# Whole float32 layers for block 0, weights split one turn later, and row sums of blocks 1 to 6 transposed and reduced on VectorE, in a two-layer graph network on one core

## The chip, the core and the metric

One core of a Trainium2 chip runs one launch. TensorE multiplies, VectorE and ScalarE work elementwise, GpSimd makes constants and issues stores, and SyncE issues the loads; each runs its own list of instructions in order, and they wait for each other through semaphores. The metric is device microseconds (us) of one execution.

## The reference, cut to what matters

`adj` is 4096x4096 with non-negative float32 entries, `x` and `x2` are 4096x128. Everything is float32.

```
def conv(x, eps, W, b):                       # three layers, D = 128
    ax = adj @ x
    h = ax + (1 + eps) * ax
    for i in range(3):
        h = relu(h @ W[i].T + b[i])
    return h
merged = concat(conv(x, eps1, W1, b1), conv(x2, eps2, W2, b2))
x = layernorm(x + merged @ Wm.T + bm)         # over the 128 features
d = sum(adj, axis=1) ** -0.5                  # the degrees
A = d[:, None] * adj * d[None, :]
x = layernorm(x + relu(A @ x @ W))
```

## The kernel before, in words

Rows and columns of `adj` are cut into 8 blocks of 512. A unit is 512 rows by 256 columns of `adj`, stored transposed: 128 partitions by 1024 columns, two halves of 512. The first sweep has eight turns. Turn g takes the 16 units of row block g, beginning at column block g and going round. For each unit, SyncE loads it into one of 7 raw slots; ScalarE writes a high half in the reduced type fp32r (`a_hi`, L365); VectorE writes what is left (`a_lo`, L524) into one of 4 split slots, which TensorE frees. A product is three fp32r matmuls of 128x512, high by high, low by high, high by low (L865 to L867). Each half unit is multiplied by `x` and by `x2` into two sum banks, and by the finished hidden rows `hs` of column block b where b < g, for the second sweep (`ah`).

While turn g runs, the row block before it, m = g - 1, goes through the network in steps put between the units by hand (`TURN_PE`, `TURN_ACT`, `TURN_DVE`; TensorE's numbers count half units). ScalarE takes the two sums out of PSUM (`sums_out`, L380), TensorE does three layers for both branches (`layer`), ScalarE the relus (`relus`), TensorE the merge (L899), VectorE the layernorm and the split of the result (`h_normalise`, `h_high`, `h_low`, in unit 13). In blocks 0 to 6 a layer is a product of split operands: the weights are split once (`split_weights`, at the end of turn 0), ScalarE writes the hidden values twice (`hid_hi` and `hid`), VectorE makes the low halves (`sums_low` L585, `hidden_low` L592). In block 7 a layer is one float32 product of the unsplit operands (`last_layer`, L890), which TensorE runs as two instructions.

The degrees are row sums. VectorE adds the units of a turn up in `rowacc` (`accumulate`, L541, L538), folds the two halves into `rowsum` (L544), and TensorE multiplies each of the four 128-column parts of it, as weights, by a column of ones (`degree`, L872), so that the sum over partitions comes out with rows on partitions. VectorE copies it (`degree_value`, L597) and takes the inverse root (`degree`). The merge later writes the same PSUM bank.

After turn 7 a second sweep multiplies what is left of `adj` by `hs`; it and the tail (L900 on) are not changed, save for the names of counters.

Of the kernel before, what the change touches and what calls it, by code (L numbers as in the profile page):

```python
# [5 lines left out]
ALU = mybir.AluOpType  # L6
# [108 lines left out]
for k in range(N1):  # L115
# [7 lines left out]
TURN_DVE = {"sums_low": 2, "low0": 4, "low1": 6, "bm": 8, "degree_value": 9, "degree": 10, "add": 12, "stats": 12,  # L123
            "moments": 12, "root": 13, "norm": 13}
LAST_PE = {"degree": 0, "layer0": 4, "layer1": 7, "layer2": 10, "merge": 13}
LAST_ACT = {"sums": 5, "relu0": 9, "degree_sqrt": 9, "relu1": 10, "relu2": 10, "sqrt": 14}
# [24 lines left out]
def build(nc, adj, x1, x2, weights, biases, eps, bm, out):  # L151
    from contextlib import ExitStack

    with ExitStack() as ctx:
# [41 lines left out]

        rowsum = part[:, 0:BLOCK]

# [27 lines left out]
        s_mlp = sem("layer_done")  # L226
        s_deg = sem("degree_done")
        s_dinv = sem("dinv_ready")
        s_mix = sem("mix_done")
# [49 lines left out]
        def acc_count(k):  # L279
            return (k // UPB) * ACC_STEPS + k % UPB + 1  # L280

# [49 lines left out]
        @block.gpsimd  # L331
        def _(pool):
            pool.memset(ones[:, :], 1.0)
            pool.memset(hid[0][:, :], 0.0).then_inc(s_ones, 1)
            for p in range(NB - 1):
                pool.wait_ge(s_fin, p + 1)
                pool.dma_start(out[ROWS2[p]], cols(res, ROWS2[p])).then_inc(s_out_pool, 16)
            pool.wait_ge(s_out_pool, 16 * (NB - 1))

        @block.scalar  # L340
        def _(act):
# [35 lines left out]
            def sums_out(m):  # L377
                act.wait_ge(s_used, IN_A[(m + 1) * UPB - 1] + 1)
                for br in range(2):
                    nc.scalar.activation(hid_hi[br] if m < NB - 1 else hid[br][:, :], sum_bank[m % 2][br][:, :],  # L380
                                         ACT.Identity, scale=gain[:, br:br + 1]).then_inc(s_hid, 1)

            def relus(m, l):
                for br in range(2):
                    act.wait_ge(s_mlp, m * MLP_STEPS + (2 * l + br + 1))
                    c = B_LAYER[br][l]
                    if m < NB - 1 and l < LAYERS - 1:
                        nc.scalar.activation(hid_hi[br], mlp_bank[br][:, :], ACT.Relu,  # L388
                                             bias=bias[:, c:c + 1]).then_inc(s_hid, 1)
                    nc.scalar.activation(hid[br][:, :], mlp_bank[br][:, :], ACT.Relu,  # L390
                                         bias=bias[:, c:c + 1]).then_inc(s_hid, 1)
# [29 lines left out]
            for g in range(NB):  # L421
                for v in range(UPB):
# [5 lines left out]
                    if g == 0:  # L428
                        if v == 1:
                            x_high(2)  # L430
                        if 0 < v < 2 * NB - 2:
                            x_high(v + 2)
                        if v == UPB - 1:
                            split_weights()
                            act.wait_ge(s_gain, 1)
                        continue
                    if v == TURN_ACT["sums"]:
                        sums_out(g - 1)
                        if g >= 2:
                            save_part(g - 1)  # L440
# [61 lines left out]
        def _(dve):  # L502
# [30 lines left out]
            def accumulate(k):  # L533
                g, v = k // UPB, k % UPB
                if v == 0:
                    if g > 0:
                        dve.wait_ge(s_acc, g * ACC_STEPS)
# [44 lines left out]
            def sums_low(m):  # L582
                for br in range(2):
                    dve.wait_ge(s_hid, m * HID_STEPS + br + 1)
                    nc.vector.scalar_tensor_tensor(out=hid_lo[br], in0=sum_bank[m % 2][br][:, :],  # L585
                                                   scalar=gain[:, br:br + 1], in1=hid_hi[br].bitcast(F32),
                                                   op0=ALU.mult, op1=ALU.subtract).then_inc(s_hid_lo, 1)

            def hidden_low(m, l):
                for br in range(2):  # L590
                    dve.wait_ge(s_hid, m * HID_STEPS + 2 + 4 * l + 2 * br + 2)
# [78 lines left out]
            for g in range(NB):  # L670
                for v in range(UPB):
# [188 lines left out]
        def _(pe):  # L860
# [8 lines left out]
            def degree(m):  # L869
                pe.wait_ge(s_acc, (m + 1) * ACC_STEPS)  # L870
                for t in range(JT):
                    mm = nc.tensor.matmul(mix_bank[:, t:t + 1], rowsum[:, t * P:(t + 1) * P], ones[:, :],  # L872
                                          start=True, stop=True)
                mm.then_inc(s_deg, 1)

            def layer(m, l):
                for br in range(2):
                    c = slice(W_LAYER[br][l], W_LAYER[br][l] + D)
                    pe.wait_ge(s_hid, m * HID_STEPS + (br + 1 if l == 0 else 2 + 4 * (l - 1) + 2 * br + 2))
                    nc.tensor.matmul(mlp_bank[br][:, :], w_hi[:, c], hid_hi[br], start=True, stop=False)  # L880
                    nc.tensor.matmul(mlp_bank[br][:, :], w_lo[:, c], hid_hi[br], start=False, stop=False)  # L881
                    pe.wait_ge(s_hid_lo, m * HID_LO_STEPS + 2 * l + br + 1)
                    nc.tensor.matmul(mlp_bank[br][:, :], w_hi[:, c], hid_lo[br], start=False, stop=True)\  # L883
                      .then_inc(s_mlp, 1)

            def last_layer(l):
                for br in range(2):
                    pe.wait_ge(s_hid, (NB - 1) * HID_STEPS + (2 * l + br + 1))
                    c = W_LAYER[br][l]
# [3 lines left out]
            def merge(m):  # L893
                pe.wait_ge(s_hid, m * HID_STEPS + (HID_STEPS if m < NB - 1 else HID_LAST))

# [8 lines left out]
            def extra(x):  # L904
                i, b, u = x
                if x == EXTRA[4][0]:

                    pe.wait_ge(s_hid, (NB - 2) * HID_STEPS + 2)
                    pe.wait_ge(s_hid_lo, (NB - 2) * HID_LO_STEPS + 2)
                pe.wait_ge(s_h, b + 1)  # L910
# [10 lines left out]
            for g in range(NB):  # L921
                for v, (b, u) in enumerate(TURN[g]):
# [11 lines left out]
                    for half in range(UT):  # L934
# [16 lines left out]
                        if h == TURN_PE["layer0"]:  # L951
                            if g == 1:
                                pe.wait_ge(s_w_lo, 1)
                            layer(g - 1, 0)
                        if h == TURN_PE["layer1"]:
                            layer(g - 1, 1)
                        if h == TURN_PE["layer2"]:
                            layer(g - 1, 2)
                        if h == TURN_PE["degree"]:
# [33 lines left out]
            for m, (i, b, u) in enumerate(UNITS2[:FIRST_OF[ROWS2[-1]]]):  # L993
                j0 = b * JT + u * UT
                if m == FIRST_OF[i] and i > 0:
# [3 lines left out]
                    elif i == 2:  # L999
                        pe.wait_ge(s_hid, (NB - 1) * HID_STEPS + 2)  # L1000
                    else:
# [3 lines left out]
                for half in range(UT):  # L1005
# [7 lines left out]
                    if h == LAST_PE["layer0"]:  # L1013
                        last_layer(0)
                    if h == LAST_PE["layer1"]:
                        last_layer(1)
                    if h == LAST_PE["layer2"]:
                        last_layer(2)
                    if h == LAST_PE["merge"]:
# [15 lines left out]

            pe.wait_ge(s_hid, (NB - 1) * HID_STEPS + HID_LAST)
            for m in range(FIRST_OF[ROWS2[-1]], N2):
# [51 lines left out]
```

## Time and profile before

| | |
|---|---|
| median of three runs | 609.82 us (609.09 to 611.29) |
| the profiled execution | 610.26 us; its span, first to last instruction, 608.4 us |
| TensorE matmul busy | 594.6 us, 98% of the span, 2752 instructions |
| VectorE busy | 499.7 us, 82%, 801 instructions |
| ScalarE busy | 299.4 us, 49% |
| GpSimd busy | 4.7 us |

In the profile PE is TensorE, DVE is VectorE, ACT is ScalarE, POOL is GpSimd and SP is SyncE; L865 is line 865 of the kernel. A busy TensorE is not one at its peak, since its matmuls are pipelined and overlap: the distance from one start to the next says what each costs. Turn 1 runs from about 53 to 109 us, turn 2 to 165 us, the first sweep ends near 490 us.

### The profile page before, as it was taken

How to read it: one execution, taken by the hardware profiler on the slowest of the kernel's cores; microseconds unless marked ns; L12 is line 12 of the kernel's file. 1: busy time of each engine (PE TensorE's matmuls, PEld its weight loads, DVE VectorE, ACT ScalarE, POOL GpSimd, SP SyncE). 2: the span in 40 equal slices, each digit the busy share in tenths (PEclk: the TensorE clock that was granted, in tenths of full speed). 3: DMA queues.
4: the chain of work that ended last, by engine and by line, in shares of the span. 5: the costliest groups of instructions: out<-in, count | busy, mean ns of one | idle time of the engine just before them, and what ended most of it. 6: DMA issues, size and time to landing. Idle time of an engine off the chain costs nothing.

```text
span 608.4 us, 7492 instructions
## 1 busy us (share of the span) xinstructions
PE 594.6 (98%) x2752; PEld 491.6 (81%) x2752; DVE 499.7 (82%) x801; ACT 299.4 (49%) x406; POOL 4.7 (1%) x13
## 2 busy tenths in 40 slices
PE   8999999999999999999999999999999999999994
PEld 4787887888888888888888888888888877888893
DVE  4999999989798959785968596677476965999997
ACT  5745643553363245324532272225454255778885
POOL 0000000000000000000000000000000000000001
PEclk9999999999999999999999999999999999999997
DMA  8865774554454326433543453343474646899962
GB/s 312 318 243 179 238 228 137 189 164 148 138 173 161 124 98 193 153 105 103 181 132 103 138 163 114 104 138 107 143 260 148 207 157 199 297 382 346 341 232 88
DMA packets 32997, 112.31 MB, mean 185 GB/s; under 512 B 3968, under 2 KB 4864, under 8 KB 32960
## 3 DMA queue, kind: packets, MB, share of 16 engines
q1 hardware_dynamic: 32112, 109.73, 53.6%
q0 software_dynamic: 560, 1.84, 0.8%
q8 instruction: 22, 0.36, 0.3%
q10 hardware_dynamic: 288, 0.26, 0.2%
q14 instruction: 15, 0.12, 0.1%
HBM read 109.71 MB, written 2.10 MB: 184 GB/s over the span
## 4 chain that ended last, share of the span: by engine, by line
PE 76%; DVE 17%; DMA 3%; issue 2%; SPq 1%; ACT 1%; DVEq 0%; ACTq 0%
PE sum L865 17%; PE sum L867 17%; PE sum L866 17%; PE ah L865 5%; PE ah L867 5%; PE ah L866 5%; DVE a_lo L524 5%; DVE rowacc L541 5%; PE mix L899 2%; DMA part<-x 2%; DVE x_lo L524 1%; PE mlp L880 1%; PE mlp L883 1%; PE mlp L881 1%; DMA raw<-adj 1%
## 5 line engine op out<-in xcount | busy, mean ns | idle before, releaser
L365 ACT ACTIVATE a_hi<-raw 128x1024 fp32r<-128x1024 f32 x155 | 163.2, 1061 | 205.9 <-PE ah L867 138.9
L524 DVE TENSOR_TENSOR a_lo<-raw,a_hi 128x1024 fp32r<-128x1024 f32 x155 | 188.7, 1222 | 72.0 <-ACT a_hi L365 71.5
L865 PE MATMUL sum<-a_hi,x_hi 128*128 128x512 f32 x512 | 202.1, 395 | 2.9 <-DVE a_lo L524 2.9
L866 PE MATMUL sum<-a_lo,x_hi 128*128 128x512 f32 x512 | 199.7, 390 | 0.0
L867 PE MATMUL sum<-a_hi,x_lo 128*128 128x512 f32 x512 | 199.6, 390 | 0.0
L541 DVE TENSOR_TENSOR rowacc<-rowacc,raw 128x1024 f32<-128x1024 f32 x120 | 146.3, 1219 | 0.1
L865 PEld LDWEIGHTS sum<-a_hi,x_hi 128*128 128x128 f32 x512 | 96.3, 188 | 24.7 <-issue 3.4
L867 PEld LDWEIGHTS sum<-a_hi,x_lo 128*128 128x128 f32 x512 | 96.2, 188 | 20.3
L866 PEld LDWEIGHTS sum<-a_lo,x_hi 128*128 128x128 f32 x512 | 96.4, 188 | 19.8 <-issue 0.4
L524 DVE TENSOR_TENSOR x_lo<-raw,x_hi 128x1024 fp32r<-128x1024 f32 x44 | 52.4, 1216 | 5.2 <-ACT x_hi L365 5.2
L365 ACT ACTIVATE x_hi<-raw 128x1024 fp32r<-128x1024 f32 x44 | 44.9, 1056 | 12.6 <-PE ah L867 6.8
L865 PE MATMUL ah<-a_hi,hs_hi 128*128 128x512 f32 x124 | 48.4, 390 | 0.0
L867 PE MATMUL ah<-a_hi,hs_lo 128*128 128x512 f32 x124 | 48.3, 390 | 0.0
L866 PE MATMUL ah<-a_lo,hs_hi 128*128 128x512 f32 x124 | 48.3, 389 | 0.0
L390 ACT ACTIVATE hid<-mlp,bias 128x512 f32<-128x512 f32 x48 | 32.8, 688 | 17.8 <-PE mlp L883 15.3
L867 PEld LDWEIGHTS ah<-a_hi,hs_lo 128*128 128x128 f32 x124 | 23.3, 188 | 4.9
L866 PEld LDWEIGHTS ah<-a_lo,hs_hi 128*128 128x128 f32 x124 | 23.3, 188 | 4.8
L865 PEld LDWEIGHTS ah<-a_hi,hs_hi 128*128 128x128 f32 x124 | 23.3, 188 | 4.8
L388 ACT ACTIVATE hs_hi<-mlp,bias 128x512 fp32r<-128x512 f32 x28 | 19.1, 682 | 4.9 <-PE mlp L883 4.9
L585 DVE SCALAR_TENSOR_TENSOR hs_lo<-sum,gain,hs_hi 128x512 fp32r<-128x512 f32 x14 | 9.9, 747 | 12.1 <-ACT hs_hi L380 12.1
L865 PE MATMUL sum<-x_hi,hs_hi 128*128 128x512 f32 x44 | 18.8, 426 | 0.0
L592 DVE TENSOR_TENSOR hs_lo<-hid,hs_hi 128x512 fp32r<-128x512 f32 x28 | 18.0, 687 | 0.0
(111 smaller groups left out, 558.7 us busy)
## 6 DMA issues: line engine op xcount, KB each, us to landing
raw<-adj SPq DMA_DIRECT2D x199, 512.0 KB, 3.8
res<-x SPq DMA_DIRECT2D x7, 256.0 KB, 5.2
part<-x SPq DMA_DIRECT2D x7, 256.0 KB, 7.2
out<-res POOLq DMA_DIRECT2D x7, 256.0 KB, 2.3
wts<-weights SPq DMA_DIRECT2D x1, 576.0 KB, 5.2
raw<-adj SPq DMA_DIRECT2D x2, 256.0 KB, 3.5
out<-res SPq DMA_DIRECT2D x2, 128.0 KB, 1.7
res<-x ACTq DMA_DIRECT2D x1, 128.0 KB, 3.4
```

The lines of the kernel that those rows point to most:

```text
L365: nc.scalar.activation(hi[:, c], slot(n), ACT.Copy).then_inc(s_hi, 1)
L388: nc.scalar.activation(hid_hi[br], mlp_bank[br][:, :], ACT.Relu, bias=bias[:, c:c + 1]).then_inc(s_hid, 1)
L390: nc.scalar.activation(hid[br][:, :], mlp_bank[br][:, :], ACT.Relu, bias=bias[:, c:c + 1]).then_inc(s_hid, 1)
L524: nc.vector.tensor_tensor(lo[:, c], slot(n), hi[:, c].bitcast(F32), ALU.subtract).then_inc(s_lo, 1)
L541: nc.vector.tensor_tensor(rowacc[:, :], rowacc[:, :], slot(AT[k]), ALU.add).then_inc(s_acc, 1)
L585: nc.vector.scalar_tensor_tensor(out=hid_lo[br], in0=sum_bank[m % 2][br][:, :], scalar=gain[:, br:br + 1], in1=hid_hi[br].bitcast(F32), op ...
L592: nc.vector.tensor_tensor(hid_lo[br], hid[br][:, :], hid_hi[br].bitcast(F32), ALU.subtract).then_inc(s_hid_lo, 1)
L865: nc.tensor.matmul(acc[:, :], w_hi[:, wc], hi[:, ac], start=first, stop=False)
L866: nc.tensor.matmul(acc[:, :], w_hi[:, wc], lo[:, ac], start=False, stop=False)
L867: return nc.tensor.matmul(acc[:, :], w_lo[:, wc], hi[:, ac], start=False, stop=last)
L880: nc.tensor.matmul(mlp_bank[br][:, :], w_hi[:, c], hid_hi[br], start=True, stop=False)
L899: mm = nc.tensor.matmul(mix_bank[:, t * D:(t + 1) * D], hid[br][:, t * P:(t + 1) * P], wts[:, W_MERGE[br]:W_MERGE[br] + D], start=(br == 0 ...
```

## The change

Block 0's layers become whole float32 products, as those of block 7 are (`SPLIT_LAYERS` are blocks 1 to 6); block 0 then needs no high and low halves of its hidden values, so ScalarE and VectorE leave them out. The split of the weights moves from the end of turn 0 to units 8 (ScalarE) and 9 (VectorE) of turn 1. For blocks 1 to 6 VectorE transposes the row sums in blocks of 32x32 and adds them over 32 columns, which gives 128x16 numbers; one TensorE product with a 0/1 matrix `same_row`, which has ones where two partitions are equal modulo 32, adds them over partitions, and four copies of 32 partitions each pick the degrees out. GpSimd makes the matrix after block 0's degree. All of this lies in the unused part of `part`, and `rowsum` moves into `rowacc`.

```diff
-HID_STEPS = 2 + 4 * (LAYERS - 1) + 2
-HID_LAST = 2 * (LAYERS + 1)
+WEIGHTS_AT = 8
+SPLIT_LAYERS = range(1, NB - 1)
+HID_STEPS = [2 + 4 * (LAYERS - 1) + 2 if m in SPLIT_LAYERS else 2 * (LAYERS + 1) for m in range(NB)]
-ACC_STEPS = UPB + 1
+DEGREE_FAST = range(1, NB - 1)
+ACC_STEPS = [UPB + 3 if g in DEGREE_FAST else UPB + 1 for g in range(NB)]
+QUAD = 32
...
-        rowsum = part[:, 0:BLOCK]
+        rowsum = [part[:, 0:BLOCK] if g == 0 else rowacc[:, 0:BLOCK] for g in range(NB)]
+        turned = rowacc[:, BLOCK:UNIT]
+        quad_sums = part[:, 0:BLOCK // QUAD]
+        same_row = part[:, P:2 * P]
...
         # GpSimd
+            pool.wait_ge(s_deg, 1)
+            pool.memset(same_row, 0.0).then_inc(s_same, 1)
+            for d in range(7):
+                pool.wait_ge(s_same, d + 1)
+                pool.affine_select(out=same_row, in_=same_row, pattern=[[-1, P]], base=QUAD * (3 - d),
+                                   channel_multiplier=1, compare_op=ALU.not_equal, fill=1.0).then_inc(s_same, 1)
...
         # ScalarE
-                    nc.scalar.activation(hid_hi[br] if m < NB - 1 else hid[br][:, :], sum_bank[m % 2][br][:, :],
+                    nc.scalar.activation(hid_hi[br] if m in SPLIT_LAYERS else hid[br][:, :], sum_bank[m % 2][br][:, :],
...
-                    if m < NB - 1 and l < LAYERS - 1:
+                    if m in SPLIT_LAYERS and l < LAYERS - 1:
...
-                            split_weights()
                             act.wait_ge(s_gain, 1)
                         continue
+                    if g == 1 and v == WEIGHTS_AT:
+                        split_weights()
...
         # VectorE, accumulate
-                    nc.vector.tensor_tensor(rowsum, rowacc[:, 0:BLOCK], rowacc[:, BLOCK:UNIT],
-                                            ALU.add).then_inc(s_acc, 1)
+                    nc.vector.tensor_tensor(rowsum[g], rowacc[:, 0:BLOCK], turned, ALU.add).then_inc(s_acc, 1)
+                    if g in DEGREE_FAST:
+                        dve.wait_ge(s_acc, acc_count(k) + 1)
+                        nc.vector.transpose(turned, rowsum[g]).then_inc(s_acc, 1)
+                        dve.wait_ge(s_acc, acc_count(k) + 2)
+                        dve.wait_ge(s_xp, x_count(0))
+                        dve.wait_ge(s_deg, g)
+                        nc.vector.tensor_reduce(quad_sums, turned.rearrange("p (b k) -> p b k", k=QUAD),
+                                                mybir.AxisListType.X, ALU.add).then_inc(s_acc, 1)
...
         # VectorE, degree_value
-                nc.vector.tensor_copy(value[0], mix_bank[:, 0:JT]).then_inc(s_root[0], 1)
+                if m not in DEGREE_FAST:
+                    nc.vector.tensor_copy(value[0], mix_bank[:, 0:JT]).then_inc(s_root[0], 1)
+                    return
+                for a in range(P // QUAD):
+                    rows_a = slice(a * QUAD, (a + 1) * QUAD)
+                    ins = nc.vector.tensor_copy(value[0][rows_a, :], mix_bank[rows_a, a:BLOCK // QUAD:P // QUAD])
+                ins.then_inc(s_root[0], 1)
...
         # VectorE, turns
-                    if g > 0 and v == TURN_DVE["sums_low"]:
+                    if g - 1 in SPLIT_LAYERS and v == TURN_DVE["sums_low"]:
                         sums_low(g - 1)
-                    if g > 0 and v == TURN_DVE["low0"]:
+                    if g - 1 in SPLIT_LAYERS and v == TURN_DVE["low0"]:
                         hidden_low(g - 1, 0)
...
-                        if v == UPB - 1:
-                            split_weights()
                         continue
-                    if v == TURN_DVE["low1"]:
+                    if g == 1 and v == WEIGHTS_AT + 1:
+                        split_weights()
+                    if v == TURN_DVE["low1"] and g - 1 in SPLIT_LAYERS:
                         hidden_low(g - 1, 1)
...
         # TensorE
-                pe.wait_ge(s_acc, (m + 1) * ACC_STEPS)
+                pe.wait_ge(s_acc, sum(ACC_STEPS[:m + 1]))
+                if m in DEGREE_FAST:
+                    if m == DEGREE_FAST[0]:
+                        pe.wait_ge(s_same, 8)
+                    nc.tensor.matmul(mix_bank[:, 0:BLOCK // QUAD], same_row, quad_sums, start=True, stop=True)\
+                      .then_inc(s_deg, 1)
+                    return
...
-            def last_layer(l):
+            def whole_layer(m, l):
...
                         if h == TURN_PE["layer0"]:
                             if g == 1:
+                                pe.wait_ge(s_w, 64)
+                            if g == SPLIT_LAYERS[0] + 1:
                                 pe.wait_ge(s_w_lo, 1)
-                            layer(g - 1, 0)
+                            (layer if g - 1 in SPLIT_LAYERS else whole_layer)(g - 1, 0)
```

## Rows read from the trace of the kernel before

**Rows 1.** Waits of TensorE, whole span: who waited for whom, total us, times, longest.
```profile
PE sum L865 <- DVE a_lo L524: 2.9, 3, 1.3
...
PE mlp L883 <- DVE hs_lo L585: 0.9, 1, 0.9
```

**Rows 2.** Timeline of TensorE in turn 1: start, duration; the layers.
```profile
56.17 0.39 PE L880 MATMUL mlp<-hs_hi,w_hi 128*128 128x512 f32 x1
...
58.72 0.39 PE L865 MATMUL sum<-a_hi,x_hi 128*128 128x512 f32 x1
...
65.54 0.39 PE L880 MATMUL mlp<-hs_hi,w_hi 128*128 128x512 f32 x1
...
66.90 0.39 PE L865 MATMUL sum<-a_hi,x_hi 128*128 128x512 f32 x1
...
73.70 0.39 PE L880 MATMUL mlp<-hs_hi,w_hi 128*128 128x512 f32 x1
...
75.38 0.40 PE L865 MATMUL sum<-a_hi,x_hi 128*128 128x512 f32 x1
```

**Rows 3.** Waits of VectorE from 24 to 102 us.
```profile
DVE a_lo L524 <- ACT a_hi L365: 0.6, 1, 0.6
```

**Rows 4.** Timeline of TensorE at unit 14 of turn 1.
```profile
99.69 0.39 PE L867 MATMUL sum<-a_hi,x_lo 128*128 128x512 f32 x1
101.04 0.50 PE L865 MATMUL sum<-a_hi,x_hi 128*128 128x512 f32 x1 [0.97 <-DVE a_lo L524]
101.38 0.40 PE L866 MATMUL sum<-a_lo,x_hi 128*128 128x512 f32 x1
```

**Rows 5.** Timeline of TensorE at block 7's first whole layer.
```profile
500.12 1.88 PE L890 MATMUL mlp<-hid,wts 128*128 128x512 f32 x4
...
502.07 0.40 PE L866 MATMUL sum<-x_lo,hs_hi 128*128 128x512 f32 x1
```

**Rows 6.** Timeline of ScalarE at block 0's sums.
```profile
54.90 1.25 ACT L380 ACTIVATE hs_hi<-sum,gain 128x512 fp32r<-128x512 f32 x2
```

**Rows 7.** Timeline of VectorE in turn 1.
```profile
56.89 1.41 DVE L585 SCALAR_TENSOR_TENSOR hs_lo<-sum,gain,hs_hi 128x512 fp32r<-128x512 f32 x2
58.21 2.48 DVE L541 TENSOR_TENSOR rowacc<-rowacc,raw 128x1024 f32<-128x1024 f32 x2
...
64.21 1.29 DVE L592 TENSOR_TENSOR hs_lo<-hid,hs_hi 128x512 fp32r<-128x512 f32 x2
65.41 2.48 DVE L541 TENSOR_TENSOR rowacc<-rowacc,raw 128x1024 f32<-128x1024 f32 x2
...
99.77 1.22 DVE L524 TENSOR_TENSOR a_lo<-raw,a_hi 128x1024 fp32r<-128x1024 f32 x1
```

**Rows 8.** Timeline of TensorE at block 1's degree.
```profile
132.45 0.95 PE L872 MATMUL mix<-ones,part 128*128 128x1 f32 x8
...
133.58 0.40 PE L866 MATMUL sum<-a_lo,x_hi 128*128 128x512 f32 x1
```

**Rows 9.** Groups of instructions on VectorE: count, busy us, mean ns, idle before.
```profile
L544 DVE TENSOR_TENSOR part<-rowacc 128x512 f32<-128x512 f32 x8 | 5.5, 692 | 0.3
...
L597 DVE COPY root<-mix 128x4 f32<-128x4 f32 x8 | 1.3, 157 | 1.7 <-PE mix L872 1.7
```

**Rows 10.** Timelines, first unit of turns 2 and 4: VectorE's low half, TensorE's start.
```profile
105.03 1.22 DVE L524 TENSOR_TENSOR a_lo<-raw,a_hi 128x1024 fp32r<-128x1024 f32 x1
...
109.33 0.39 PE L865 MATMUL sum<-a_hi,x_hi 128*128 128x512 f32 x1
...
212.75 1.23 DVE L524 TENSOR_TENSOR a_lo<-raw,a_hi 128x1024 fp32r<-128x1024 f32 x1 [0.59 <-ACT a_hi L365]
...
223.64 0.39 PE L865 MATMUL sum<-a_hi,x_hi 128*128 128x512 f32 x1
```

**Rows 11.** Groups of instructions on GpSimd.
```profile
L334 POOL MEMSET hid<- 128x512 f32 x1 | 0.5, 524 | 0.0
...
L1082 POOL MEMSET const-float32-0.0<- 128x1 f32 x1 | 0.1, 98 | 0.2 <-issue 0.2
```

More of the change, by code:

```diff
@@ L227, in build @@
         s_deg = sem("degree_done")
+        s_same = sem("same_row_ready")
         s_dinv = sem("dinv_ready")
@@ L279, in acc_count, with hid_count, hid_lo_count @@
         def acc_count(k):
-            return (k // UPB) * ACC_STEPS + k % UPB + 1
+            return sum(ACC_STEPS[:k // UPB]) + k % UPB + 1
+        def hid_count(m):
+            return sum(HID_STEPS[:m])
+        def hid_lo_count(m):
+            return HID_LO_STEPS * (m - SPLIT_LAYERS[0])
         def x_count(b):
@@ L536, in accumulate @@
                     if g > 0:
-                        dve.wait_ge(s_acc, g * ACC_STEPS)
+                        dve.wait_ge(s_acc, sum(ACC_STEPS[:g]))
                     nc.vector.tensor_copy(rowacc[:, :], slot(AT[k])).then_inc(s_acc, 1)
@@ L583, in sums_low @@
                 for br in range(2):
-                    dve.wait_ge(s_hid, m * HID_STEPS + br + 1)
+                    dve.wait_ge(s_hid, hid_count(m) + br + 1)
                     nc.vector.scalar_tensor_tensor(out=hid_lo[br], in0=sum_bank[m % 2][br][:, :],
@@ L590, in hidden_low @@
                 for br in range(2):
-                    dve.wait_ge(s_hid, m * HID_STEPS + 2 + 4 * l + 2 * br + 2)
+                    dve.wait_ge(s_hid, hid_count(m) + 2 + 4 * l + 2 * br + 2)
                     nc.vector.tensor_tensor(hid_lo[br], hid[br][:, :], hid_hi[br].bitcast(F32),
@@ L869, in degree @@
             def degree(m):
-                pe.wait_ge(s_acc, (m + 1) * ACC_STEPS)
+                pe.wait_ge(s_acc, sum(ACC_STEPS[:m + 1]))
[5 more added lines that the diff above has]
+                    return
                 for t in range(JT):
-                    mm = nc.tensor.matmul(mix_bank[:, t:t + 1], rowsum[:, t * P:(t + 1) * P], ones[:, :],
+                    mm = nc.tensor.matmul(mix_bank[:, t:t + 1], rowsum[m][:, t * P:(t + 1) * P], ones[:, :],
                                           start=True, stop=True)
@@ L893, in merge @@
             def merge(m):
-                pe.wait_ge(s_hid, m * HID_STEPS + (HID_STEPS if m < NB - 1 else HID_LAST))
+                pe.wait_ge(s_hid, hid_count(m) + HID_STEPS[m])
                 pe.wait_ge(s_root[0], 2 * m * ROOT_STEPS + 1)
@@ L906, in extra @@
                 if x == EXTRA[4][0]:
-                    pe.wait_ge(s_hid, (NB - 2) * HID_STEPS + 2)
-                    pe.wait_ge(s_hid_lo, (NB - 2) * HID_LO_STEPS + 2)
+                    pe.wait_ge(s_hid, hid_count(NB - 2) + 2)
+                    pe.wait_ge(s_hid_lo, hid_lo_count(NB - 2) + 2)
                 pe.wait_ge(s_h, b + 1)
@@ L952, in _ @@
                             if g == 1:
+                                pe.wait_ge(s_w, 64)
+                            if g == SPLIT_LAYERS[0] + 1:
                                 pe.wait_ge(s_w_lo, 1)
-                            layer(g - 1, 0)
+                            (layer if g - 1 in SPLIT_LAYERS else whole_layer)(g - 1, 0)
                         if h == TURN_PE["layer1"]:
-                            layer(g - 1, 1)
+                            (layer if g - 1 in SPLIT_LAYERS else whole_layer)(g - 1, 1)
                         if h == TURN_PE["layer2"]:
-                            layer(g - 1, 2)
+                            (layer if g - 1 in SPLIT_LAYERS else whole_layer)(g - 1, 2)
                         if h == TURN_PE["degree"]:
@@ L999, in _ @@
                     elif i == 2:
-                        pe.wait_ge(s_hid, (NB - 1) * HID_STEPS + 2)
+                        pe.wait_ge(s_hid, hid_count(NB - 1) + 2)
                     else:
@@ L1013, in _ @@
                     if h == LAST_PE["layer0"]:
-                        last_layer(0)
+                        whole_layer(NB - 1, 0)
                     if h == LAST_PE["layer1"]:
-                        last_layer(1)
+                        whole_layer(NB - 1, 1)
                     if h == LAST_PE["layer2"]:
-                        last_layer(2)
+                        whole_layer(NB - 1, 2)
                     if h == LAST_PE["merge"]:
@@ L1034, in last_unit @@
                 return mm
-            pe.wait_ge(s_hid, (NB - 1) * HID_STEPS + HID_LAST)
+            pe.wait_ge(s_hid, hid_count(NB - 1) + HID_STEPS[NB - 1])
             for m in range(FIRST_OF[ROWS2[-1]], N2):
```

6 lines of the change are left out of this document (3 added, 3 removed).

## The prediction, made before the changed kernel ran

> **What bounds the kernel.** I read the page's busy times first (the table above): TensorE stands first by far. That alone proves little, since matmuls overlap, so I read next who TensorE waited for: in all of its 608.4 us two kinds of waits before the tail count, 2.9 us for the low half of a unit and 0.9 us for the low half of a hidden layer, both made by VectorE [rows 1]. In the timeline the matmuls of 512 columns start 0.227 us apart wherever nothing disturbs them: six of them take 1.36 us, from 65.54 to 66.90 [rows 2]. Asked for 102 to 590 us, the list of TensorE's waits is empty. So from the middle of turn 1 to the tail the time is the sum of what TensorE issues. An instruction less there is time gained one for one; a VectorE instruction more costs nothing while its result comes before TensorE asks for it.
>
> Turn 1 is the exception. VectorE waited for others only once, 0.6 us, between 24 and 102 us [rows 3], so there it is full, and three times TensorE stands still for it: in layer 0 of block 0 (56.17 to 58.72 is 2.55 us for six matmuls of 1.36), in layer 2 (73.70 to 75.38, 1.68) [rows 2], and at unit 14 of the turn: three starts that would be two spacings (0.45) apart, 99.69 to 101.38, are 1.69 apart, a loss of 1.24 [rows 4].
>
> **Block 0's layers as whole products.** Removed: 18 matmuls in turn 1, 5.59 us with their stalls (2.55 + 1.36 + 1.68). Added: six whole float32 products. The trace has the same step for block 7: four instructions for two products, 500.12 to 502.07 with one ordinary spacing in it, so 1.95 - 0.23 = 1.72 us [rows 5]. Three layers: 5.16. TensorE gains 0.43 us. Without the stalls the exchange would lose 3 x 0.36 = 1.08 us; that is the low end of this term. The new products wait for ScalarE's outputs only: the two sums were written from 54.90 us on, both within 1.25 us [rows 6], and TensorE needs the first at 56.17, the second 0.86 later; I take no wait. ScalarE loses four activations of the turn, and it is not the bound. The new wait for the weights costs nothing: the old split, at the end of turn 0, waited for the same transfer.
>
> **VectorE in turn 1.** Removed: three pairs of low halves. From start to next start they hold the engine 58.21 - 56.89 = 1.32 us, 65.41 - 64.21 = 1.20, and 1.20 again in the third pair, of the same form [rows 7]: 3.72 us. The split of the weights (one ScalarE instruction, and one of VectorE of 768 columns, under the 1.22 us of 1024 [rows 7]; no DMA) moves from the end of turn 0 to units 8 and 9 of turn 1. It stays ahead of unit 14, so it gives nothing there; behind it in VectorE's queue stand the degree steps and units 10 on. TensorE first needs its result in turn 2. So the low half of unit 14 ends at 99.77 + 1.22 - 3.72 = 97.3 [rows 7]. TensorE, without its stall, would ask for it at 99.69 + 0.23 = 99.92, and 0.43 earlier by the layers: 99.49. That leaves 2.2 us of lead where 1.1 was missing, so the whole 1.24 us stall goes. Part of the 3.72 may be lost in waiting for free split slots (VectorE can lead by four units); up to 2 us of that is covered.
>
> **Degrees of blocks 1 to 6.** Removed on TensorE in turns 2 to 7: eight instructions each (four products in two passes). Their cost is 133.58 - 132.45 less one spacing: 1.13 - 0.23 = 0.90 us [rows 8], and the other five read 0.90 to 0.91 too. Inside the group they start about 0.11 apart although they move one column: each has its own weight load. Added: one product in two passes with 16 columns, so two loads instead of eight. Six starts of 0.112 fewer: 0.90 - 0.67 = 0.23 us. Bounds: at least nothing (0), at most a pair at a layer product's rate, 2 x 0.43 = 0.86. I take 0.23, since 16 columns are far nearer to 1 than to 512 and the load sets the pace. Six blocks: 6 x 0.67 = 4.0 us gained, bounds 0.3 and 5.4.
>
> VectorE gets the transpose and the reduction of 128x512, which the trace doesn't show. Nearest row: an elementwise instruction of that size, 0.69 us [rows 9]; both wait on the one before, about 0.08 us more each: 1.55. Below, half of that; above, I let the transpose be four times as dear, 2.8 us, 3.7 together. The degree becomes four copies of 32 partitions for one of 0.16 us [rows 9]: at most 0.5 more. What hides it: in turn 2 the first unit's low half ends at 106.25 and TensorE takes it up at 109.33, 3.1 us later [rows 10]; after the change VectorE is some 3.4 us earlier there and TensorE 1.7, so 4.8 - 1.55 = 3.2 remain, and 1.1 even with the dear transpose. By turn 4 the lead is 223.64 - 213.98 = 9.7 [rows 10]. The new waits are old by then: the reduction waits for the degree of the block before, made in the seventh unit of its turn, and TensorE asks for the reduction in the seventh unit of the next, behind which its other matmuls stand. The rowsums now lie in the accumulator itself, which the next turn's first copy overwrites; that copy follows the reduction on VectorE anyway. The Trainium skill ("Vector Engine (DVE) Microarchitecture Reference", 3.8) gives the 32x32 transpose one element per cycle per lane; no row here shows it, and the estimate from that would equal the 0.69 taken.
>
> **The matrix of ones on GpSimd.** One memset and seven selects, after block 0's degree (79 us), so in the crowded turn. Two memsets price the engine: 0.52 us for 512 elements, 0.10 for one [rows 11]. Eight instructions at 128 elements are 1.6 us by interpolation, at most 4.2 at 0.52 each. TensorE needs the matrix at 132 us [rows 8]; the stores queued behind it belong to the last part of the kernel. Its cover is 50 us: nothing.
>
> **Sum.** 0.43 + 1.24 + 4.0 = 5.7 us. The profiled execution took 610.26 us (span 608.4 and 1.86 around it): 604.6. The median of the runs, 609.82, lies 0.44 below it: 604.1. The tail is unchanged and starts earlier by the sum; its transfers are released by the same engines and move with it.
>
> **Rivals.** *The port.* The selects read and write SBUF beside VectorE's two-input subtractions. If each held VectorE for its length, unit 14 would come up to 4.2 us later against a lead of 2.2: TensorE loses up to 2.0 again, a gain of 3.7, 606.1. For it: the work falls in the turn where VectorE is full [rows 3]. Against: the interpolated 1.6 us fits in the lead. The Trainium skill ("SBUF — State Buffer", "SBUF: two separate sides") says that GpSimd and a VectorE instruction with two SBUF inputs take a shared port pair from each other for a whole instruction when the GpSimd one reads SBUF; no run here shows it yet. Chance 0.12.
>
> *The short product isn't short.* If 16 columns cost a whole pair of 0.43, the degree gains 0.3 in all; with the 1.67 of turn 1 that is 2.0 us, 607.9, at the edge of what can be told from no change. Against: one column at 0.11. Chance 0.06, and 0.04 that the layers wait for ScalarE and turn 1 gives nothing either (609.5).
>
> *The short product is free.* Then 6 x 0.90 + 1.67 = 7.1: 602.8. Chance 0.06.
>
> *VectorE becomes the bound (slower).* It decides where a turn's added work passes its lead: over 9.7 us a turn from turn 4 on. To lose the 5.7 and 1.8 more, each of the six turns must stall about 1.3 us, 11 us of new work for the 1.55 priced, so a transpose near 10 us, fourteen times an elementwise pass. The time would be about 612. For it: the operation isn't in the trace. Chance 0.03.
>
> **Numbers.** My forecast: 604.1, chance 0.69; its own range is 602.8 to 605.6 (runs spread 609.09 to 611.29, and the product's price is uncertain). With the port and the free product, the range is 602.3 to 607.0. Under 0.3% (1.8 us) is about what a measurement of this kernel can't tell from no change. Faster by more: 0.69 + 0.12 + 0.06 and half of the long product's 0.06, so 0.90. Within: the other half and 0.04, so 0.07. Slower 0.03.
>
> **What will show it.** Right: TensorE's waits hold nothing of the hidden low halves nor of unit 14; block 0's layers are three groups of four instructions of 1.72 us; each degree of blocks 1 to 6 is two instructions with the next matmul but one 0.46 us on instead of 1.13; no new waits of TensorE after 102 us; VectorE's busy time falls 3.7 in turn 1 and rises 10 to 13 later. Wrong: a wait at unit 14 with GpSimd's selects just ahead of it; a wait for the sums in layer 0; spacings of 0.43 in the degree; TensorE waiting for a low half at the head of turn 2.

## The result and the profile after

The changed kernel takes 603.85 us (603.46 to 604.59, four runs) against 609.84 for the kernel before (609.09 to 611.29, four runs): a ratio of 0.9902, with a 95% interval of 0.9889 to 0.9914. The profiled execution took 603.75 us, its span is 602.0. Two later series of the same kernel gave 604.16 against 610.13 and 604.38 against 609.92, so the gain is 5.5 to 6.0 us.

The page's first part, the busy times, reads so after the change:

```profile
span 602.0 us, 7453 instructions
...
PE 589.5 (98%) x2710; PEld 486.0 (81%) x2710; DVE 507.5 (84%) x825; ACT 297.4 (49%) x402; POOL 10.9 (2%) x21
```

TensorE issues 42 matmuls fewer and VectorE is busy 7.8 us longer. TensorE's waits over the whole span, in answer to [rows 1]:

```profile
PE sum L1037 <- DVE hid L783: 2.4, 2, 1.7
PE sum L905 <- DVE a_lo L551: 2.0, 2, 1.5
PE mix L965 <- POOL hid L352: 1.4, 1, 1.4
```

The wait for the low half of a hidden layer is gone. The two for a unit's low half now both lie before 21 us, outside the change, and the L1037 wait lies in the tail. Between 102 and 585 us the list is empty, as it was.

Three stretches of TensorE's timeline (start, duration, line, tiles, count): layer 0 of block 0 with what follows it, unit 14 of turn 1, and the degree of block 1. They answer to [rows 2], [rows 4] and [rows 8].

```profile
55.12 0.39 PE L907 MATMUL sum<-a_hi,x_lo 128*128 128x512 f32 x1
55.35 1.88 PE L936 MATMUL mlp<-hid,wts 128*128 128x512 f32 x4
56.67 0.79 PE L905 MATMUL sum<-a_hi,x_hi 128*128 128x512 f32 x1
57.30 0.40 PE L906 MATMUL sum<-a_lo,x_hi 128*128 128x512 f32 x1
...
98.54 0.39 PE L907 MATMUL sum<-a_hi,x_lo 128*128 128x512 f32 x1
98.77 0.39 PE L905 MATMUL sum<-a_hi,x_hi 128*128 128x512 f32 x1
98.99 0.39 PE L906 MATMUL sum<-a_lo,x_hi 128*128 128x512 f32 x1
...
129.82 0.39 PE L907 MATMUL sum<-a_hi,x_lo 128*128 128x512 f32 x1
130.05 0.29 PE L914 MATMUL mix<-part 128*128 128x16 f32 x2
130.18 0.48 PE L905 MATMUL sum<-a_hi,x_hi 128*128 128x512 f32 x1
130.50 0.40 PE L906 MATMUL sum<-a_lo,x_hi 128*128 128x512 f32 x1
```

Layer 0 starts one spacing after the matmul ahead of it, so it waits for nothing; from 55.35 to 57.30 is 1.95, less one spacing 1.72 us, and layers 1 and 2 read the same. Unit 14 starts at 98.77, 0.23 after its neighbour: no stall. The degree runs from 130.05 to 130.50, 0.45, less one spacing 0.22 us, and 0.22 in all six blocks, where eight instructions took 0.90 or 0.91.

VectorE's groups for the new work (operation, tiles, count, then busy us and mean ns of one, then idle time ahead), which the trace of before could only bound:

```profile
L574 DVE STREAM_TRANSPOSE rowacc<-rowacc 128x512 f32<-128x512 f32 x6 | 4.3, 712 | 0.2
L578 DVE TENSOR_REDUCE part<-rowacc 128x16 f32<-128x512 f32 x6 | 4.1, 686 | 0.2
...
L636 DVE COPY root<-mix 32x4 f32<-32x4 f32 x24 | 3.8, 157 | 0.6 <-PE mix L914 0.4
```

From the starts of TensorE's instructions I made a ledger, before and after, in us. Each stretch runs from the first matmul of one unit to that of another.

| stretch | before | after | difference |
|---|---|---|---|
| start of the span to turn 1 | 53.45 | 52.63 | -0.82 |
| turn 1, units 0 to 7 (the layers) | 25.48 | 25.15 | -0.33 |
| units 7 to 13 | 18.26 | 18.26 | 0 |
| unit 13 to turn 2 (the stall) | 12.14 | 10.88 | -1.26 |
| turn 2 to the last unit of turn 7 (six degrees) | 382.36 | 378.12 | -4.24 |
| from there to the last matmul | 106.22 | 106.20 | -0.02 |
| last matmul to the end | 10.49 | 10.72 | +0.23 |

The sum is -6.44, the difference of the spans (608.40 and 601.96). The first line lies ahead of every changed instruction of TensorE. Two later traces of the changed kernel started turn 1 at 52.74 and 53.40, so 0.82 is a start that varies from run to run. The change itself gives 0.33 + 1.26 + 4.24 = 5.83, of which the tail gives 0.23 back (TensorE's first wait there grew from 0.49 to 0.70; the two later traces have 10.72 and 10.71 in the last line too, and why is not shown).

### The profile page after: what moved, and what is told of

It reads as the page before. It is cut to its first block, busy times and chain, and to the rows that moved or that the text cites. A ratio compares the mean times of both kernels' runs of the same rounds, so it can differ in the third digit from the quotient of the medians.

```text
span 602.0 us, 7453 instructions
## 1 busy us (share of the span) xinstructions
PE 589.5 (98%) x2710; PEld 486.0 (81%) x2710; DVE 507.5 (84%) x825; ACT 297.4 (49%) x402; POOL 10.9 (2%) x21
## 4 chain that ended last, share of the span: by engine, by line
PE 81%; DVE 11%; issue 3%; DMA 2%; SPq 1%; ACT 1%; DVEq 0%
PE sum L905 20%; PE sum L906 20%; PE sum L907 20%; PE ah L905 4%; PE ah L907 4%; PE ah L906 4%; DVE x_lo L551 4%; PE mix L945 2%; DVE a_lo L551 2%; PE mlp L936 2%; PE mlp L927 1%; PE mlp L926 1%; PE mlp L929 1%; DMA part<-x 1%; DMA raw<-adj 1%
## 5 line engine op out<-in xcount | busy, mean ns | idle before, releaser
L414 ACT ACTIVATE hs_hi<-mlp,bias 128x512 fp32r<-128x512 f32 x24 | 16.4, 684 | 4.6 <-PE mlp L929 4.6
L619 DVE SCALAR_TENSOR_TENSOR hs_lo<-sum,gain,hs_hi 128x512 fp32r<-128x512 f32 x12 | 8.5, 747 | 12.1 <-ACT hs_hi L406 12.1
L907 PE MATMUL sum<-x_hi,hs_lo 128*128 128x512 f32 x44 | 17.2, 390 | 0.0
```

The lines of the kernel that those rows point to most:

```text
L907: return nc.tensor.matmul(acc[:, :], w_lo[:, wc], hi[:, ac], start=False, stop=last)
```

## Experiments

Eleven runs followed, of nine edited kernels and twice of the changed one, in three series with the kernel before beside them (medians 609.57, 610.13, 609.92). Edits are against the changed kernel; `...` marks what is left out of them. VectorE's lead at a unit is the time from the end of its low half to TensorE's first use of it.

### One half of the change at a time

The degrees alone: block 0's layers are split again, and the weights are split where they were.

```diff
-SPLIT_LAYERS = range(1, NB - 1)
+SPLIT_LAYERS = range(0, NB - 1)
...
+                            split_weights()
...
-                    if g == 1 and v == WEIGHTS_AT:
-                        split_weights()
...
```

> The degree product alone: block 0 keeps its split layers and the weights are split at the end of turn 0, as before. Theory (TensorE's list of instructions sets the time): each of six degrees costs TensorE 0.22 us instead of 0.90, 0.68 to 0.70 gained six times, 4.2 us, so 0.993 of the time before (about 605.7), and the three stalls of turn 1 stay, 1.2 us in layer 0, 0.3 in layer 2 and 1.2 at unit 14, the last one a little longer for the selects on GpSimd. Rival (the gain is VectorE's relief in turn 1): under 1 us gained, 0.998 or more.

Measured: 606.65 us, ratio 0.9954 [0.994, 0.9967], 0.9 more than expected. From turn 2 to turn 7 TensorE needs 378.18, 4.18 less than before: the degree term is confirmed by itself. But units 0 to 7 of turn 1 took 25.71 (0.23 more than before) and unit 14 stalled longer. TensorE's timeline there; the bracket is the idle time and who ended it:

```profile
99.16 0.39 PE L906 MATMUL sum<-a_hi,x_lo 128*128 128x512 f32 x1
101.01 0.50 PE L904 MATMUL sum<-a_hi,x_hi 128*128 128x512 f32 x1 [1.47 <-DVE a_lo L550]
101.34 0.39 PE L905 MATMUL sum<-a_lo,x_hi 128*128 128x512 f32 x1
```

99.16 to 101.34 is 2.18 where two spacings are 0.45: 1.73 lost, against 1.24 before [rows 4]. TensorE had begun turn 1 0.76 us earlier than before, yet unit 14 begins at 101.01 against 101.04: VectorE sets that time, and an early start of TensorE is swallowed there. VectorE's first low half of the turn had also ended earlier, at 51.91 against 52.43, but beside the selects it lost 0.5 again (see "The port").

The layers alone: every degree is made with ones, `rowsum` lies in `part`, GpSimd makes no matrix.

```diff
-DEGREE_FAST = range(1, NB - 1)
+DEGREE_FAST = range(0)
...
-        rowsum = [part[:, 0:BLOCK] if g == 0 else rowacc[:, 0:BLOCK] for g in range(NB)]
+        rowsum = [part[:, 0:BLOCK] for g in range(NB)]
...
-            pool.memset(same_row, 0.0).then_inc(s_same, 1)
...
```

> Block 0's whole layers and the later split of the weights alone; all degrees are made as before and GpSimd makes no matrix. Theory: 0.43 us from the layers and 1.24 from the stall at unit 14, 1.7 us, so 0.997 of the time before (about 608.2); unit 14's low half comes about 2.0 us ahead of its use (1.58 in the changed kernel, and 0.4 more without the selects). Rival (the degree is cheap to leave alone and VectorE's relief carries the gain): 4 us or more gained, 0.993.

Measured: 608.39 us, ratio 0.9978 [0.997, 0.9987]. Units 0 to 7 took 25.32, the step from unit 13 to 14 2.72 as in the changed kernel, turns 2 to 7 382.36 as before. VectorE's lead at unit 14 was 1.64 us, less than the 2.0 expected, without any work of GpSimd. The selects are not free for that. VectorE's low halves of units 9 and 14, without selects (this kernel) and with them (the changed kernel):

```profile
77.19 1.22 DVE L545 TENSOR_TENSOR a_lo<-raw,a_hi 128x1024 fp32r<-128x1024 f32 x1
...
96.61 1.22 DVE L545 TENSOR_TENSOR a_lo<-raw,a_hi 128x1024 fp32r<-128x1024 f32 x1
```

```profile
76.07 1.23 DVE L551 TENSOR_TENSOR a_lo<-raw,a_hi 128x1024 fp32r<-128x1024 f32 x1
...
95.97 1.22 DVE L551 TENSOR_TENSOR a_lo<-raw,a_hi 128x1024 fp32r<-128x1024 f32 x1
```

The same work takes 19.42 us without selects and 19.90 with them: 0.48 of the lead goes to the selects. Here VectorE came to unit 9 with a smaller lead (5.65 against 6.07), which hides that at unit 14.

The two halves give 2.9 and 1.2 us by their medians, together 4.1, and the whole change 5.5 to 6.0. By the ledger from turn 1 on they give 3.45 and 1.42, together 4.87 of the 5.83. Of the 0.96 that is missing, 0.73 lies in turn 1 of the degrees alone (0.23 and 0.50), where TensorE still waits for VectorE, and 0.17 in the layers alone (25.32 against 25.15).

### Where the weights are split

```diff
+                            split_weights()
...
-                    if g == 1 and v == WEIGHTS_AT:
-                        split_weights()
...
```

Both engines split them at the end of turn 0 again.

> The changed kernel with the weights split at the end of turn 0 again, the rest as changed. Theory: VectorE has 1.7 us of lead at the first unit of turn 1 and needs 0.87 more there, and the same work is then missing before unit 14, so TensorE waits nowhere new: the changed kernel's time, 603.9 within 1 us. Rival (the move of the split pays): TensorE stalls at the head of turn 1 or in layer 0, 0.9 us or more is lost, 604.8 or more.

Measured: 604.29 us, ratio 0.9916 [0.9903, 0.9928], every stretch from turn 1 to turn 7 as in the changed kernel. The lead at unit 14 is 1.81. The move is worth nothing by itself.

### The port

Three times as many selects, in the same place (the later ones fill what is filled already):

```diff
-            for d in range(7):
-                pool.wait_ge(s_same, d + 1)
+            for n in range(21):
+                d = n % 7
+                pool.wait_ge(s_same, n + 1)
...
-                        pe.wait_ge(s_same, 8)
+                        pe.wait_ge(s_same, 22)
```

> The changed kernel with the seven selects on GpSimd made three times over, 21 in turn 1. Theory: a select stretches VectorE's work by about 0.06 us (0.43 for seven) and mostly waits itself; 14 more cost VectorE 0.9 us of the 1.58 us lead at unit 14: no stall, 603.9 within 1 us. Rival (each holds VectorE for its own length of 0.30 us or more): 4.2 us or more on VectorE, the lead is passed and TensorE loses 2.6 us or more, 606.5 or more.

Measured: 604.59 us, ratio 0.9914 [0.9902, 0.9927]; turn 1 stretch for stretch as in the changed kernel. GpSimd's group of this kernel:

```profile
L360 POOL TENSOR_SCALAR_AFFINE_SELECT part<-part 128x128 f32<-128x128 f32 x21 | 13.5, 641 | 3.1 <-POOL part L356 0.2
```

13.5 us of selects took 0.55 us from the lead (1.58 to 1.03; 0.06 of it was missing at unit 9 already), less than the 0.9 expected, and nothing from the time. In the changed kernel the selects cost TensorE nothing.

They do cost something where VectorE has no lead. To see that, I took the degrees alone (first experiment) and let GpSimd begin only when turn 1's row sums were done:

```diff
-            pool.wait_ge(s_deg, 1)
+            pool.wait_ge(s_acc, sum(ACC_STEPS[:2]))
```

> The degree product alone, as in the first experiment, with GpSimd's matrix made after the row sums of block 1 instead of in turn 1. Theory (the selects stretched VectorE by 0.43 us or somewhat more in the turn where it is full, and TensorE's stall at unit 14 by as much): that stall is back at 1.2 to 1.3 us against 1.74 in the first experiment, so some 0.5 us less, and 0.994 to 0.995 of the time before. Rival (that stall grew because TensorE began turn 1 earlier in that run): 1.7 us or more again wherever turn 1 begins at 52.7 us.

Measured: 606.11 us, ratio 0.9946 [0.9933, 0.9959]. TensorE's timeline at unit 14 and at layer 0 of turn 2:

```profile
99.10 0.39 PE L906 MATMUL sum<-a_hi,x_lo 128*128 128x512 f32 x1
100.48 0.50 PE L904 MATMUL sum<-a_hi,x_hi 128*128 128x512 f32 x1 [0.99 <-DVE a_lo L550]
100.81 0.39 PE L905 MATMUL sum<-a_lo,x_hi 128*128 128x512 f32 x1
...
111.73 0.39 PE L926 MATMUL mlp<-hs_hi,w_lo 128*128 128x512 f32 x1
112.25 0.50 PE L928 MATMUL mlp<-hs_lo,w_hi 128*128 128x512 f32 x1
112.59 0.40 PE L925 MATMUL mlp<-hs_hi,w_hi 128*128 128x512 f32 x1
```

At unit 14 now 1.26 is lost (1.71 less 0.45), 0.47 less than with the selects beside it. Turn 1 began later here (53.28 against 52.69), so the rival's own test was not met. But TensorE came to unit 13 at 96.66 in the first experiment and at 96.60 here, and VectorE's first low half of turn 1 ended within 0.05 us in the two kernels (51.91 and 51.86), so this is the selects' price at VectorE, as the 0.48 above. The gain is given back in turn 2: the selects now run from 106.52 to 112.56, and layer 0 loses 0.41 (111.73 to 112.59 is 0.86 for two spacings). The two profiled executions agree (605.82 and 605.78), and the two intervals overlap. So the selects cost half a microsecond in both places where VectorE was late, and moving them only moved it. That a shared port is the cause is argued and not shown by this.

### How much lead there is

Six more VectorE instructions of 256 columns between the low halves of units 11 and 12 of turn 1 (their results are not used):

```diff
+                    if g == 1 and v == 11:
+                        for n in range(6):
+                            if n > 0:
+                                dve.wait_ge(s_more, n)
+                            nc.vector.tensor_tensor(part[:, 2 * P:4 * P], wts[:, 0:2 * P], wts[:, 2 * P:4 * P], ALU.add).then_inc(s_more, 1)
...
```

> The changed kernel with six more VectorE instructions of 0.42 us, 2.5 us in all, put in before the units 12 to 14 of turn 1; their result is not used. Theory (turn 1 costs what VectorE lacks of its lead at unit 14, which is 1.58 us): TensorE waits 0.9 to 1.0 us at unit 14 and nowhere else, about 604.8. Rival (the stall at unit 14 went for another cause than VectorE's relief, or other waits of VectorE take the work up): no wait there, 603.9.

Measured: 605.74 us, ratio 0.9927 [0.9911, 0.9944]. VectorE's timeline has them in one row, with the low half behind them; TensorE's shows the stall back at unit 14:

```profile
85.16 2.81 DVE L740 TENSOR_TENSOR part<-wts 128x256 f32<-128x256 f32 x6
87.89 1.22 DVE L552 TENSOR_TENSOR a_lo<-raw,a_hi 128x1024 fp32r<-128x1024 f32 x1
```

```profile
98.62 0.39 PE L913 MATMUL sum<-a_hi,x_lo 128*128 128x512 f32 x1
99.95 0.50 PE L911 MATMUL sum<-a_hi,x_hi 128*128 128x512 f32 x1 [0.95 <-DVE a_lo L552]
100.29 0.39 PE L912 MATMUL sum<-a_lo,x_hi 128*128 128x512 f32 x1
```

98.62 to 100.29 is 1.67, so 1.22 lost. VectorE's next row starts at 87.89, 2.73 after 85.16; less the lead of 1.58 that is 1.15 late, and 0.11 more for the slower restart (0.34 where a spacing is 0.23), together 1.26 where 1.22 was lost. The expectation had left the restart out. The median lies 1.58 above that of the changed kernel beside it (604.16); this kernel's runs spread by 1.3, so the price is taken from the trace.

Eight more transposes in each of the six turns (each repeats the first):

```diff
-                        nc.vector.transpose(turned, rowsum[g]).then_inc(s_acc, 1)
+                        for n in range(MORE + 1):
+                            dve.wait_ge(s_acc, acc_count(k) + 1 + n)
+                            nc.vector.transpose(turned, rowsum[g]).then_inc(s_acc, 1)
...
```

> The changed kernel with each of the six transposes made nine times over, 8 x 0.75 = 6.0 us more VectorE work at the end of each of turns 1 to 6, 36 us in all. Theory (VectorE's work costs only what passes its lead at the head of a turn, which is 3.0 us in turn 2, 5.5 in turn 3 and 8.3 to 9.0 later): TensorE loses 3.0 us in turn 2, 0.5 to 2 in turn 3 and nothing in turns 4 to 7, so 3.5 to 5 us, about 608. Rival (VectorE at 84% busy is near its bound, so that most of its new work shows): 15 us or more lost, 619 or more.

Measured: 611.25 us, ratio 1.0021 [1.0009, 1.0033], 7.1 more than the changed kernel beside it. VectorE at the head of turn 2, and TensorE's waits over the span:

```profile
102.17 6.68 DVE L576 STREAM_TRANSPOSE rowacc<-rowacc 128x512 f32<-128x512 f32 x9
108.89 0.69 DVE L580 TENSOR_REDUCE part<-rowacc 128x16 f32<-128x512 f32 x1
109.50 1.22 DVE L552 TENSOR_TENSOR a_lo<-raw,a_hi 128x1024 fp32r<-128x1024 f32 x1
```

```profile
PE sum L907 <- DVE a_lo L552: 5.0, 4, 3.3
PE mlp L931 <- DVE hs_lo L621: 2.4, 2, 1.2
```

Some 36 us of new VectorE work cost 7.1: 3.4 at the head of turn 2, 0.5 at that of turn 3, 1.4 at layer 0 of each, 0.1 for each of the four restarts, nothing in turns 4 to 7. That is more than the 3.5 to 5 expected: the expectation had left out the second waiter, the hidden low halves of layer 0, which stand in VectorE's queue behind the late unit.

### The other two degrees

Block 0's degree made fast too, with the matrix made in turn 0 and the weights split at unit 14:

```diff
-WEIGHTS_AT = 8
+WEIGHTS_AT = 14
...
-DEGREE_FAST = range(1, NB - 1)
+DEGREE_FAST = range(0, NB)
...
-            pool.wait_ge(s_deg, 1)
+            pool.wait_ge(s_xp, x_count(0))
+            pool.wait_ge(s_acc, 11)
...
```

> The changed kernel with blocks 0 and 7 transposed and reduced on VectorE too, the matrix made in turn 0 (after its tenth unit is added up) and the weights split behind unit 14 of turn 1. Theory: two more degrees at 0.70 us less on TensorE, 1.4 us below the changed kernel (about 602.4); VectorE gets 2.0 us more in turn 1 and 1.3 less (selects and weights), so 0.9 us of lead remains at unit 14 and TensorE doesn't wait. Rival (turn 1 has no room for it): a wait of 0.7 us or more at unit 14, the changed kernel's time or more.

Measured: 603.73 us, ratio 0.9896 [0.9879, 0.9912]; the changed kernel beside it took 604.16. Both degrees are 0.7 us shorter, but TensorE's waits are back:

```profile
PE sum L907 <- DVE a_lo L552: 2.1, 3, 0.8
PE mlp L931 <- DVE hs_lo L621: 0.6, 1, 0.6
```

The expectation (602.4, no wait) failed and its rival held. The step from unit 13 to 14 takes 3.60 instead of 2.72, and layer 0 of turn 2 waits 0.6: TensorE arrives 0.7 earlier at unit 14, while VectorE has a transpose and a reduction more to do in turn 0 (1.35 us) and splits the weights behind unit 14.

Block 7's degree alone, where VectorE has room:

```diff
-DEGREE_FAST = range(1, NB - 1)
+DEGREE_FAST = range(1, NB)
```

> The changed kernel with block 7's degree made by transpose and reduction too; turn 1 is as in the changed kernel. Theory: TensorE's list is 0.70 us shorter at the head of the second sweep, where VectorE stood idle 5.9 us, so 0.7 us below the changed kernel, 0.989 of the time before, and no new wait. Rival (turn 7's end or the second sweep is bound by VectorE or the loads, so that the place takes the gain up): the changed kernel's time, and a wait of TensorE or a longer tail in its place.

Measured: 603.35 us (602.95 to 604.11), ratio 0.9898 [0.9885, 0.9912]. The degree of block 7 takes 0.22 instead of 0.90, and the stretch behind turn 7 105.56 instead of 106.20 (106.51 and 106.07 in the two later traces of the changed kernel). It is the fastest of all, 1.0 us under the changed kernel beside it, but the two intervals overlap.

### The changed kernel again

No edit, one run in each of the later series, as a measure for the others.

> The changed kernel once more, for a comparison on the same chip. Theory: 0.990 of the time before, 0.224 us for each of the six degrees and no wait at unit 14, and a first use of turn 1's units that differs from run to run with the first loads. Rival (the changed kernel's first profile was a lucky one): 0.993 or more.

> The changed kernel a third time, beside the two others on one chip: 0.990 of the time before, 0.224 us for each of six degrees.

Measured: 604.16 us, ratio 0.99 [0.9886, 0.9915], and 604.38, 0.9913 [0.9899, 0.9927]. From the head of turn 1 to the last unit of turn 7 every stretch of the ledger came out as in the first trace.

## Why the prediction was right, point by point

Forecast 604.1, measured 603.85, through the mechanism forecast; the terms:

**Block 0's layers**: 0.43 was forecast, 0.33 measured. The whole layers cost 1.72 each, as block 7's did [rows 5], and wait for nothing. The 0.10 that is missing lies about where the matmuls start again behind a whole layer: from 57.30 ten spacings take 2.31 us, to 59.61, where ten of 0.227 are 2.27, and that three times.

**Unit 14**: 1.24 forecast, 1.26 measured. The mechanism is shown from both sides: with the hidden low halves kept the stall stays (first experiment), with 2.7 us of other work put into VectorE's queue it returns. The low half of unit 14 was to end at 97.3, and VectorE's timeline has 97.18 (the rows below it are the end of the turn's sums, with the new work):

```profile
95.97 1.22 DVE L551 TENSOR_TENSOR a_lo<-raw,a_hi 128x1024 fp32r<-128x1024 f32 x1
97.10 1.22 DVE L568 TENSOR_TENSOR rowacc<-rowacc,raw 128x1024 f32<-128x1024 f32 x1
...
101.35 0.71 DVE L574 STREAM_TRANSPOSE rowacc<-rowacc 128x512 f32<-128x512 f32 x1
102.10 0.69 DVE L578 TENSOR_REDUCE part<-rowacc 128x16 f32<-128x512 f32 x1
102.70 1.22 DVE L551 TENSOR_TENSOR a_lo<-raw,a_hi 128x1024 fp32r<-128x1024 f32 x1
```

That this is so near is in part luck. From the end of its first low half of turn 1 to that of unit 14 VectorE needed 48.56 us before and 46.23 now: 3.72 less for the low halves [rows 7], which thus came free in full, 0.87 more for the split of the weights and 0.48 more beside the selects. It began the turn 1.48 earlier (50.95 against 52.43), of which the split moved out of turn 0 explains 0.87.

The lead was 1.58, not 2.2, and it is 1.58 in all three traces of the changed kernel, whether turn 1 began at 52.63 or 53.40. The prediction named the four split slots as a limit to it; the rows show another one, the order of ScalarE's queue. ScalarE in the changed kernel before unit 9, then VectorE's low half of unit 9 in the third trace of this kernel (in the first it is the row at 76.07 shown above):

```profile
73.54 0.69 ACT L416 ACTIVATE hid<-mlp,bias 128x512 f32<-128x512 f32 x1 [1.72 <-PE mlp L936]
74.40 0.69 ACT L416 ACTIVATE hid<-mlp,bias 128x512 f32<-128x512 f32 x1 [0.17 <-PE mlp L936]
74.99 1.05 ACT L391 ACTIVATE a_hi<-raw 128x1024 fp32r<-128x1024 f32 x1
```

```profile
76.84 1.22 DVE L551 TENSOR_TENSOR a_lo<-raw,a_hi 128x1024 fp32r<-128x1024 f32 x1 [0.73 <-ACT a_hi L391]
```

The high half of unit 9 stands behind the relus of layer 2, which wait for TensorE's product; it needed no further wait once they were done. In the first trace it ended at 76.04 and VectorE began its low half at 76.07; in the third VectorE was there 0.73 us early and waited. So the lead at unit 9 is 6.07 in all three, however far ahead VectorE was, and from there to unit 14 it falls by 4.49, 0.48 of it the selects'. Without them the same cap would leave 2.06, by this estimate, so most of the 0.6 that is missing from the forecast is the selects' and the rest the cap's. Where VectorE came later than that high half, the lead was smaller: 5.67 at unit 9 and 1.18 at unit 14 with the nine transposes, a kernel whose turn 1 is the same up to there. No run moved the relus, so the cap is read from the rows and not tested.

**Degrees**: 4.0 forecast, 4.24 measured with all, 4.18 alone. Each fell from 0.905 to 0.224, so 0.68, and the rest of the 0.70 to 0.71 a turn lies in the matmuls just behind. The product with 16 columns is as short as one with a single column: two instructions, their starts 0.112 apart, as the eight of before were.

**The new VectorE work** was priced at 1.55 for the transpose and reduction and at most 0.5 more for the copies. From 101.35 to 102.70 is 1.35, less than priced from the elementwise pass and its waits [rows 9]; four copies of 157 ns instead of one are 0.47 more. By the groups shown above the new work is 4.3 + 4.1 + 2.8 = 11.2 us (the copies less the one of before), within the 10 to 13 named. The lead at the head of turn 2 was forecast at 3.2 from [rows 10] and is 3.01. The Trainium skill ("Vector Engine (DVE) Microarchitecture Reference", 3.8) gives the 32x32 transpose one element per cycle per lane; the 0.71 measured agrees with the 0.69 of an elementwise pass, and no figure above needs it.

**GpSimd** was mispriced. "At most 4.2" for eight instructions, from the memsets of [rows 11], was passed: the new memset took 0.205, as interpolated, the seven selects 6.0 (the last section shows why). The cover of 50 us held all of it.

**The rivals.** The port fell as a cost to this kernel: the selects took 0.48 of VectorE's lead, not 4.2, and show in the time only where no lead covers them. The long product fell, 0.22 against 0.43; the free product fell too, since 0.22 is not nothing. VectorE as the bound needs less than I wrote: 7.3 us a turn from the first transpose to the next low half (102.17 to 109.50), not 11, already took back all of the gain, because turns 2 and 3 have leads of 3.0 and 5.5 and not the 9.7 of turn 4, and a late unit makes layer 0 late as well.

The median lies 0.25 below the forecast, less than what separates the three series (603.85, 604.16, 604.38). The terms erred by -0.10, +0.02 and +0.24, and the tail, held to be unchanged, took 0.23; that these nearly cancel is luck. The profiled execution's 603.75 was forecast at 604.6, and its earlier start of 0.82 is about the difference.

## What to carry to other kernels

A stall of the bounding engine at one unit is repaired by what is taken out of the feeding engine's queue anywhere ahead of that unit, and the repair is worth the stall and no more: what is left over is lead, which the order of another engine's queue can cap. Two halves of a change are not priced apart if one of them loads the engine that the other relieves: here they gave 2.9 and 1.2 alone and 5.5 to 6.0 together. When work is hidden behind a lead, take the smallest lead of all turns and list every waiter behind it in the queue.

## What the runs showed of the hardware

GpSimd's selects and VectorE's two-input instructions disturb each other unequally. The group and the timeline of GpSimd in the changed kernel, and two rows of VectorE beside it:

```profile
L359 POOL TENSOR_SCALAR_AFFINE_SELECT part<-part 128x128 f32<-128x128 f32 x7 | 6.0, 862 | 1.1 <-POOL part L356 0.2
```

```profile
78.42 6.89 POOL L359 TENSOR_SCALAR_AFFINE_SELECT part<-part 128x128 f32<-128x128 f32 x7 [0.24 <-POOL part L356]
```

```profile
80.45 1.31 DVE L568 TENSOR_TENSOR rowacc<-rowacc,raw 128x1024 f32<-128x1024 f32 x1
...
82.08 0.29 DVE L595 SCALAR_TENSOR_TENSOR root<-root 128x4 f32<-128x4 f32 x1
```

A select took between 0.295 and 1.153 us, median 1.084: short where VectorE had only small instructions, long beside its additions and subtractions of 1.22. VectorE's own instruction went from 1.22 to 1.31, a small one from 0.16 to 0.29; 0.48 us in all, by the two kernels compared under the first experiments. The Trainium skill ("SBUF — State Buffer", "SBUF: two separate sides") says that a GpSimd instruction that reads SBUF and a VectorE instruction with two SBUF inputs block each other: whichever starts second waits until the first is done, for the whole instruction. For GpSimd the trace agrees: a select is 0.8 us longer beside an instruction of 1.22. For VectorE it does not, and the measurement decides: VectorE loses about 0.1 to a select of 0.3. Why so little was not tried.

A float32 product by 16 columns and one by a single column cost TensorE the same here, 0.112 us from start to start of its two instructions. And the start of turn 1 moved by 0.8 us between traces of the same kernel: in the changed one this reaches turn 2 in full (it begins at 106.92 and 107.69). With split layers TensorE's waits for VectorE in turn 1 swallow it: the two traces of the degrees alone (matrix early and late) began the turn at 52.69 and 53.28, and its unit 7 at 78.40 and 78.34.
